# When GpSimd splits the last expert's weights, and which engine adds expert 7's share

### What is the reference?

```python
x = x + tanh(g_xattn) * attention(layernorm(x), ctx)      # causal self attention + cross attention
xf = layernorm(x)
logits = silu(xf @ rw1 + rb1) @ rw2 + rb2                 # router, 128 -> 512 -> 8
k_prob, k_index = softmax(top_2(logits)), ...
for e in range(8):
    we = sum(where(k_index == e, k_prob, 0))
    out += we * (silu(xf @ w1[e] + b1[e]) @ w2[e] + b2[e])   # 128 -> 512 -> 128
x = x + tanh(g_ffn) * out
```

### What does the change do?

The split of the last entry waits, in GpSimd's stream, until VectorE has written the low part of the second element's rows (`x_lo_done` at 2). GpSimd's additions end with expert 6; expert 7's share is added by VectorE, after the last `hidden_lo` and before expert 8's output is weighed, and TensorE's transposes of `acc` wait for a semaphore of this addition.

```diff
+        last_added = sem("last_added")
...
             def turn_sum():
 
-                pe.wait_ge(added, E - 2)
+                pe.wait_ge(last_added, 1)
...
+            def add_seventh():
+
+                dve.wait_ge(weighed_done, E - 1)
+                dve.wait_ge(added, E - 3)
+                nc.vector.tensor_tensor(acc, acc, weighed[:, (E - 1) % 2, :], ALU.add).then_inc(last_added, 1)
...
             hidden_lo(E, M - 1)
+            add_seventh()
             for b in range(B):
                 weigh_last(b)
...
             def split_weights(e):
 
                 pool.wait_ge(w_loaded, (e + 1) * DMA)
+                if e == E:
+                    pool.wait_ge(x_lo_done, B)
...
-            for e in range(2, E):
+            for e in range(2, E - 1):
                 pool.wait_ge(weighed_done, e)
```

### Where does the old version spend its time?

How to read it: one execution, slowest core, us unless ns; L and a number is a source line. 1 busy time by engine, 2 the same in 40 slices (tenths; PEclk the granted TensorE clock), 3 DMA queues, 4 the chain that set the end, 5 groups by cost and what they waited for, 6 DMA issues and landing times.

```text
span 282.4 us, 5399 instructions; the slowest of 8 cores (280.6 to 282.4 us)
## 1 busy us (share of the span) xinstructions
PE 270.7 (96%) x1993; PEld 184.7 (65%) x1993; DVE 212.3 (75%) x568; ACT 186.5 (66%) x370; POOL 121.5 (43%) x132
## 2 busy tenths in 40 slices
PE   8989989999999999999999999999999889999993
PEld 2477956656766666765766676665445679888871
DVE  6379999998888978988988899995010355657995
ACT  1357306665776766866777477676999738988870
POOL 7295759525902920950770645240421060002451
PEclk9999999999999999999999999999999979999998
DMA  5446939812007006004302400200320000063001
GB/s 125 111 110 131 167 76 182 146 32 83 2 1 211 2 0 191 24 5 124 92 0 75 140 2 5 82 0 2 85 77 0 2 0 0 5 169 129 1 2 37
DMA packets 8837, 18.56 MB, mean 66 GB/s; under 512 B 1791, under 2 KB 4576, under 8 KB 8810
## 3 DMA queue, kind: packets, MB, share of 16 engines
q1 hardware_dynamic: 8810, 18.21, 25.5%
HBM read 11.07 MB, written 2.18 MB: 47 GB/s over the span
## 4 chain that ended last, share of the span: by engine, by line
PE 80%; DVE 12%; ACT 3%; issue 3%; POOL 0%; DVEq 0%; ACTq 0%; POOLq 0%
PE ps_s L522 20%; PE ps_y L603 16%; PE ps_a L570 11%; DVE max_x L1092 6%; PE ps_m L570 4%; PE ps_m L775 3%; PE ps_a L708 3%; PE ps_a L709 3%; PE ps_a L712 2%; PE ps_s L660 2%; DVE kx L1169 2%; PE ps_a L576 2%; PE ps_s L741 2%; ACT probs L923 1%; PE ps_s L739 1%
## 5 line engine op out<-in xcount | busy, mean ns | idle before, releaser
L1092 DVE TENSOR_REDUCE max_x<-ps_a 128x1 f32<-128x400 f32 (+1 forms) x189 | 98.8, 567 | 9.2 <-PE ps_a L570 8.4
L923 ACT ACTIVATE probs<-ps_s 128x512 f32<-128x512 f32 x154 | 80.4, 613 | 21.4 <-PE ps_s L522 21.0
L522 PE MATMUL ps_s<-q,kx 128*128 128x512 f32 x223 | 93.2, 429 | 0.0
L570 PE MATMUL ps_a<-kx,q 128*128 128x400 f32 (+1 forms) x189 | 68.1, 374 | 1.9 <-issue 1.2
L522 PEld LDWEIGHTS ps_s<-q,kx 128*128 128x128 f32 x223 | 41.2, 188 | 26.1 <-ACT probs L923 11.1
L1391 POOL TENSOR_SCALAR q<-q_rows,head_mask 128x512 fp32r<-128x512 f32 (+1 forms) x32 | 47.0, 1485 | 5.4 <-DMA q_rows<-q_parts 5.4
L923 ACT ACTIVATE k_parts<-ps_s 128x512 f32<-128x512 f32 x69 | 36.5, 616 | 9.2 <-PE ps_s L522 8.8
L1092 DVE TENSOR_REDUCE max_x<-ps_m 128x1 f32<-128x400 f32 (+1 forms) x67 | 38.0, 568 | 6.0 <-PE ps_m L570 6.0
L570 PEld LDWEIGHTS ps_a<-kx,q 128*128 128x128 f32 x189 | 35.7, 190 | 9.0 <-DVE max_x L1092 3.2
L603 PE MATMUL ps_y<-probs,v 128*9 128x256 f32 (+1 forms) x576 | 37.1, 380 | 0.1
L1402 POOL TENSOR_SCALAR_AFFINE_SELECT probs<-probs 128x512 f32<-128x512 f32 x11 | 7.0, 638 | 69.0 <-ACT probs L923 69.0
(11 more groups left out here) (209 smaller groups left out, 431.0 us busy)
## 6 DMA issues: line engine op xcount, KB each, us to landing
ctx_in<-in_ffn_w SPq DMA_DIRECT2D x8, 512.0 KB, 4.4
kx<-k_rows SPq DMA_DIRECT2D x12, 232.1 KB, 3.5
kx<-k_parts SPq DMA_DIRECT2D x9, 232.1 KB, 4.8
k_rows<-up_lo SPq DMA_DIRECT2D x3, 512.0 KB, 9.3
q_rows<-q_parts SPq DMA_DIRECT2D x21, 64.0 KB, 2.6
q<-gate_rows SPq DMA_DIRECT2D x2, 512.0 KB, 6.9
probs<-gate_rows SPq DMA_DIRECT2D x2, 512.0 KB, 8.8
q<-shift_t SPq DMA_DIRECT2D x8, 64.0 KB
```

The lines of the kernel that those rows point to most:

```text
L522: pe.matmul(out, chunk, rows, start=True, stop=True).then_inc(scores_ready, 1)
L570: mm = pe.matmul(out[:, 0:width], q_n[:, i, CROSS, qt * P:(qt + 1) * P], kx[:, g, k0:k0 + width], start=True, stop=True)
L923: act.activation(out, score_banks[score_bank(number)].rearrange("p (i n) -> p i n", n=width), ACT.Exp, scale=SCALE).then_inc(exp_done, 1)
L1092: nc.vector.tensor_reduce(out, src, AX_X, ALU.max).then_inc(unit_reduced, 1)
```

### How fast was the old version?

| | us |
|---|---|
| median time of three runs | 284.33 |
| the profiled execution's span, slowest core (3) | 282.4 |
| spans of the eight cores | 280.6 to 282.4 |
| TensorE / VectorE / ScalarE / GpSimd busy | 270.7 / 212.3 / 186.5 / 121.5 |
| mean granted clock, median of die 0 / die 1 | 0.989 / 0.998 |
| granted clock of core 3, 226.9 to 230.4 and 230.4 to 234 | 0.76 and 0.76 |
| GpSimd's first operation of the last split starts (L1412) | 226.90 |
| TensorE's wait before it transposes the second element's rows (L689) | 0.8 |
| GpSimd's addition of expert 7's share (L1466) | 274.68 to 276.34 |

### What happened to the run time?

The edit saved 1.1% of the run time.

The changed kernel took 281.67 us, the median of six runs (281.06 to 281.89), where the kernel before took 284.56 (six runs, 283.99 to 285.55). The ratio is 0.9889, with a 95% interval of 0.9869 to 0.9909: 2.9 us by the medians, 3.2 us by the ratio, with 2.6 to 3.7 in its interval. One run of the kernel before, at 311.94 us with clocks of 0.81 to 0.85 on its cores, is left out everywhere.

The account below looks back on a forecast made before the run. The prediction took TensorE, waiting for VectorE, to bound both places. From 284.33 us it took 1.4 + 0.9 = 2.3 us plus 0.4 for the clock, 2.7 in all, giving about 281.6 us, range 280.7 to 282.8.

Parts of the forecast that it names:

- The first place: Around 227 us: with the splitting later, the second element's first hidden tile starts about 1.4 us earlier, reaching the end.
- the moved splitting: At about 229 to 233 us it falls in VectorE's 4.29 us of idle time; expert 8 is needed far later.
- The end: Expert 8's last low part: without GpSimd's addition beside it, the last matmul starts near 276.05 instead of 276.94, 0.9 us.
- The clock: Die 0, 226.9 to 234 us: shorter TensorE waits may spare the fall; worth up to 1 us, counted as 0.4.
- The strongest way to the other side: Clock falls in 256-column matmuls, new addition delays weighing; half the first gain and the second gone, about 284.4 us; slower 0.03.

### Why was the prediction right?

The change took 2.9 us off the time (284.56 to 281.67 us). The main cause is shown: at two places where TensorE waits for VectorE, VectorE had stood behind GpSimd's work in SBUF, and with GpSimd out of the way a core whose clock stays up gains 2.3 us. A core whose clock falls in both kernels gains 1.7 to 2.0 us. The rest of the 2.9 us, 0.6 to 1.2 us, goes with TensorE's clock, which falls on fewer cores, and with the loss of the longest cores of the kernel before; this part is seen in counts of cores and not in a trace. The prediction said 281.6 us, from 1.4 + 0.9 us and 0.4 us for the clock.

- The first place. It forecast that without the splitting beside it VectorE scales the second element's rows 0.5 us earlier and has the low parts of the hidden activations 1.6 us earlier. TensorE's transposes of these rows came 0.57 us earlier; the two scalings took 0.60 instead of 1.17 us, the low parts 0.75 instead of 1.84 us.
- It forecast 1.4 us for the second element's first hidden tile and the same for the end. TensorE's transposes of the gates, where the first place ends, came 0.57 + 0.73 = 1.30 us earlier on a core with its clock up. The forecast counted VectorE's lead; what TensorE could gain was its waits, 0.80 and 0.72 us before and 0.22 us in all after, and that is 1.30 us. With the later split alone the kernel took 282.57 us beside 284.22, with the same stretches.
- It forecast that the moved splitting would harm nobody. It ran from 229.04 to 232.82 us on core 3 and met one low part at 232.22 (0.88 us instead of 0.41), for which TensorE did not wait.
- The end. It forecast 0.9 us, from the last low part, and that VectorE's own addition fits under the last matmul. The last matmul came 0.89 us earlier and the transposes of expert 8's output another 0.10 us. With VectorE's addition alone, the last weights split early as before, the kernel took 283.29 us beside 284.22. The addition on VectorE is not what gains: with it in place and an unread GpSimd addition of the same shape put back, the last matmul was 0.89 us late again and the kernel took 282.6 us instead of 281.67.
- The clock. It counted 0.4 us for shorter waits that may spare the fall to the lower level, which it read as coming after TensorE's two waits. That reading was wrong: on all five fallen cores of the traced execution the clock fell before the second wait (at about 227.2 to 228.8 us), so that wait, 0.72 us, is no source of the fall. The fall did become rarer: 158 of 288 cores over the runs with the early split, 30 of 120 with the late one. Where it still came, it cost more: 14.9 us against 13.75 in the stretch behind it, 1.15 us, where it had cost 0.56 to 0.87 before. Before, the slower matmuls partly ran in time that TensorE would have spent in the second wait, which was 0.44 us on one fallen core against 0.72 on a core with its clock up. The slowest of the eight cores was a fallen one in 5 of 6 runs of the kernel after, so the change keeps paying for the fall. With five filling matmuls in TensorE's waits of 219 to 227 us no core of 32 fell and the kernel took 281.08 us.
- The strongest way to the other side was that the clock falls in full work and for longer and that the new addition holds back the weighing. The clock did fall in full work on some cores, at 1.15 us each; the second half did not come about, as the addition ended at 274.94 and the weighing began at 275.03 us.

The clock's term is the one that was right by luck in part. If fallen cores were the slowest before and after and nothing else differed, the gain would be under 2.3 us, as a fallen core gains 1.7 to 2.0. What lifts it to 2.9 us is in the runs of the kernel before: in 16 of 26 the slowest core had a mean clock of only 0.986 or 0.987 and these runs have a median of 284.9 us, the other ten 283.9; with the later split no core of 120 was under 0.989. Why those cores lose more was not traced. Nor is the wait ahead of the fall its only source: with that wait left in the kernel before (0.6 of 0.8 us) and five filling matmuls in TensorE's waits of 219 to 227 us, the fallen cores went from 54 of 96 to 24 of 80 and the time from 284.4 to 283.39 us. By the Trainium skill, "TensorE: Matmul & The Clock Gate", section "What's actually happening", the clock is set by how busy TensorE has been recently. The counts agree with that: 0 of 32 cores fell with the split late and the waits filled.

### What carries over to other kernels?

When a VectorE operation with two SBUF inputs takes two or three times its usual time, look at what GpSimd does in that stretch: here a low part of 0.41 us took 1.50 us and ended 0.29 us after GpSimd's subtraction. It matters only where somebody waits for VectorE: here the same overlap a few microseconds earlier (2.38 us for two low parts at 270.09 us in the kernel after) made no wait of TensorE, and two at places with a wait cost 2.3 us. Moving the GpSimd work by a few microseconds, or giving a short piece of it to VectorE, was enough here. On eight cores a fall of the clock that comes by chance is paid in nearly every run: a fallen core was the slowest in 24 of 26 runs of the kernel before. A few unneeded matmuls in waits that exist anyway took 1.0 us off that kernel (284.4 to 283.39).

### What did the runs show of the hardware?

- The scaling of a 128x128 float32 tile, with one tensor input from SBUF, is also held up by GpSimd: 0.64 us beside a GpSimd cast of 128x512 (227.50 us on core 3 before), 0.60 us for two without (core 3 after).
- A low part of 128x512 float32 took 1.28 us for two without GpSimd's addition beside them and 2.37 us with it.
- A matmul stream of 256 columns went from 0.12 us to 0.21 us apart at the lower clock level near 228 us, and was back at 0.12 us by 232.3 us, on single cores of either die, while others ran the same instructions at the upper level throughout.
